# Two attention passes: PSUM banks regrouped into two rings, and another order of the two score matmuls in odd steps

## What was changed

The banks are grouped anew. `score_a` (two banks) and `bank` (one) become `ring`, three banks that tiles A and all users of `bank` take in turn; a table made when the program is built (`ring_plan`) says which bank each user has and whose reading it waits for. `score_b` was two pairs of banks, each for one tile B, and becomes four single banks: CAUSAL tiles B go round all four, DECAYED ones round three, and the fourth holds the second copies of the diagonal blocks of four heads, which ScalarE takes in one activation into a new tile `dups`. In the CAUSAL stage tiles A no longer borrow banks of `score_b`. In odd steps TensorE issues tile B ahead of tile A. ScalarE issues the exponential of a step one step later in its own order, behind the copies of that step. Several pieces of work stand at other steps, and the residual has a tile of its own.

```diff
-SUM_IN_SAME = {8: 0, 12: 1}
-SUM_IN_NEXT = {0: 2, 4: 3}
+SUM_IN_SAME = {10: 0, 14: 1}
+SUM_IN_NEXT = {2: 2, 6: 3}
+FLUSH_AT, HEADS_TURN_AT = 8, 12          # were 6 and 10
+RESULT_TURN_AT, RESULT_AT = (3, 0), (3, 4)   # were (2, 14) and (3, 2)
+VALUES_AT = (3, 10)                      # was (3, 14)
+RING = 3
+BRING = {DECAYED: 3, CAUSAL: 4}
+DUP = 3
...
+def ring_plan(ka, kp, kn):
+    plan, last, slot = {}, [None] * RING, 0
+    for g in range(GROUPS):
+        for u in range(UNITS):
+            if ka and (g, u) == (GROUPS - 1, UNITS - RING):
+                slot += -slot % RING
+            for name in ring_users(ka, kp, kn, g, u) + ([("a", g, u)] if ka else []):
+                plan[name] = slot % RING, last[slot % RING]
+                last[slot % RING] = name
+                slot += 1
+    return plan, last
...
-        score_a = [pb(f"score_a{i}", [P, SEQ]) for i in range(2)]
-        score_b = [pb(f"score_b{i}", [P, 2 * SEQ]) for i in range(2)]
+        ring = [pb(f"ring{i}", [P, SEQ]) for i in range(RING)]
+        score_b = [pb(f"score_b{i}", [P, SEQ]) for i in range(4)]
         heads_sum = pb("heads_sum", [P, SEQ])
-        bank = pb("bank", [P, SEQ])
...
+        def b_bank(grp, u):
+            b, g, par, kind = grp
+            n = 64 * b + UNITS * g + u
+            if kind == CAUSAL:
...
+                return score_b[u % 4], n + 1 - BRING[CAUSAL]
+            near_end = g == 0 and u < 2 and par == 0
+            return score_b[(UNITS * g + u + par) % 3], n - 1 if near_end else n - 2
...
             def score_minus_max(grp, u):
-                wait(pe, b_exped, n - 1)
+                ps, exped = b_bank(grp, u)
+                wait(pe, b_exped, exped)
...
                 if kind == DECAYED:
-                    nc.tensor.matmul(ps[:, SEQ - cut:SEQ], head_rows(par, K_DOWN, h, ROWS)[:, keys],
-                                     head_rows(par, Q_UP, h, ROWS)[:, 0:cut], start=True, stop=True)
-                    nc.tensor.matmul(ps[:, SEQ:2 * SEQ - P * kt], head_rows(par, K_UP, h, ROWS)[:, keys],
-                                     head_rows(par, Q_DOWN, h, ROWS)[:, P * kt:SEQ], start=True, stop=True)\
-                      .then_inc(b_scored, 1)
+                    def own_keys(i):
+                        own = HEADS_PER_GROUP * g + i
+                        return nc.tensor.matmul(score_b[DUP][:, P * i:P * (i + 1)],
+                                                head_rows(par, K_DOWN, own, ROWS)[:, keys],
+                                                head_rows(par, Q_UP, own, ROWS)[:, keys], start=True, stop=True)
+                    if j == 2:
+                        own_keys(0)
+                        own_keys(2).then_inc(dup_even, 1)
+                    if kt > 0:
+                        nc.tensor.matmul(ps[:, 0:P * kt], head_rows(par, K_DOWN, h, ROWS)[:, keys],
+                                         head_rows(par, Q_UP, h, ROWS)[:, 0:P * kt], start=True, stop=True)
+                    last = nc.tensor.matmul(ps[:, P * kt:SEQ], head_rows(par, K_UP, h, ROWS)[:, keys],
+                                            head_rows(par, Q_DOWN, h, ROWS)[:, P * kt:SEQ], start=True, stop=True)
+                    if j == 3:
+                        pe.wait_ge(dup_even, 16 * b + QT * g + kt + 1)
+                        own_keys(1)
+                        last = own_keys(3)
+                    last.then_inc(b_scored, 1)
...
-                        if ka:
-                            score_for_max(b, par, ka, kp, g, u)
+                        if ka and u % 2 == 0:
+                            score_for_max(b, par, ka, g, u, ring[take(("a", g, u))])
                         if now:
                             score_minus_max(now, u)
+                        if ka and u % 2:
+                            score_for_max(b, par, ka, g, u, ring[take(("a", g, u))])
...
+            def exponentials(grp, u):          # ScalarE
...
+                if j == HEADS_PER_GROUP - 1 and kind == DECAYED:
+                    nc.scalar.activation(dups[:, kt, :, :].rearrange("p j q -> p (j q)"), score_b[DUP][:, :], ACT.Exp)
+                nc.scalar.activation(probs[:, u, 0:wide], ps[:, 0:wide], ACT.Exp).then_inc(b_exped, 1)
...
+                        if late:
+                            exponentials(*late)
+                        late = (now, u) if now else None
```

More of the change, by code:

```diff
@@ L103, in scored, with ring_users @@
     return (b, g - 1, par, ka) if ka else None
+def ring_users(ka, kp, kn, g, u):
+    users = []
+    maxed = ka if g else kp
+    if maxed and u == MAX_TURN_AT[maxed]:
+        users.append(("maxt", g))
+    if u == HEADS_TURN_AT and flushed(0, g, 0, ka, kp):
+        users.append(("heads", g))
+    for name, kind, at in (("xt", kn, TURN_AT.get(kn)), ("q", kn, QUERIES_AT.get(kn)),
+                           ("qrot", kn == CAUSAL, QUERIES_TURNED_AT), ("k", kn, KEYS_AT),
+                           ("krot", kn == CAUSAL, KEYS_TURNED_AT), ("oo", kp, RESULT_TURN_AT),
+                           ("y", kp, RESULT_AT), ("v", kn, VALUES_AT)):
+        if kind and (g, u) == at:
+            users.append((name, g))
+    return users
+def ring_plan(ka, kp, kn):
[9 more added lines that the diff above has]
+    return plan, last
 def attention_program(nc, t, decayed, sems, bounded=None):
@@ L221, in max_rows @@
             return near[par][first:first + 3, k, :, :] if k < 2 else far[first:first + 3, k - 2, :, :]
-        score_a = [pb(f"score_a{i}", [P, SEQ]) for i in range(2)]
-        score_b = [pb(f"score_b{i}", [P, 2 * SEQ]) for i in range(2)]
+        ring = [pb(f"ring{i}", [P, SEQ]) for i in range(RING)]
+        ring_bf = [r[:, :].bitcast(BF16) for r in ring]
+        score_b = [pb(f"score_b{i}", [P, SEQ]) for i in range(4)]
         heads_sum = pb("heads_sum", [P, SEQ])
-        bank = pb("bank", [P, SEQ])
[L227 to L235, removed]
+        def b_bank(grp, u):
+            b, g, par, kind = grp
+            n = 64 * b + UNITS * g + u
+            if kind == CAUSAL:
+                if decayed and isinstance(b, int) and b == decayed and g == 0 and u < BRING[CAUSAL]:
+                    return score_b[u % 4], 64 * b
+                return score_b[u % 4], n + 1 - BRING[CAUSAL]
+            near_end = g == 0 and u < 2 and par == 0
+            return score_b[(UNITS * g + u + par) % 3], n - 1 if near_end else n - 2
         sp_passed, dve_passed, pool_passed = sem("sp_passed"), sem("dve_passed"), sem("pool_passed")
@@ L480, in sum_values, with add @@
                     pe.wait_ge(v_taken, b + 1)
[L481 to L484, removed]
-                    for j in range(HEADS_PER_GROUP):
[L486 to L491, removed]
+                here = slice(P * kt, P * (kt + 1))
+                def add(j, queries, moved, start, stop):
+                    return nc.tensor.matmul(heads_sum[32 * j:32 * j + HD + 1, queries],
+                                            values[par][:, kt, HEADS_PER_GROUP * g + j, :], moved,
+                                            start=start, stop=stop)
+                for j in range(HEADS_PER_GROUP):
+                    slot = HEADS_PER_GROUP * kt + j
+                    if kind == DECAYED:
+                        last = add(j, slice(0, SEQ), probs[:, slot, :], kt == 0, False)
+                    else:
+                        last = add(j, slice(P * kt, SEQ), probs[:, slot, 0:SEQ - P * kt], kt == 0, kt == QT - 1)
+                if kind == DECAYED:
+                    for j in range(HEADS_PER_GROUP):
+                        last = add(j, here, dups[:, kt, j, :], False, kt == QT - 1)
                 last.then_inc(pv_done, 1)
@@ L495, in body, with wait_released, take @@
                 p, q = b + 1, b - 1
[L497 to L501, removed]
+                plan, _ = ring_plan(ka, kp, kn)
+                first_kind = DECAYED if decayed else CAUSAL
+                _, left = ring_plan(None, None, first_kind)
+                def wait_released(name, b, kn):
+                    p, q = b + 1, b - 1
+                    if name[0] == "a":
+                        wait(pe, a_maxed, 64 * b + UNITS * name[1] + name[2] + 1)
+                    elif name[0] == "maxt":
+                        wait(pe, maxt_taken, GROUPS * b + name[1])
+                    elif name[0] == "heads":
+                        wait(pe, ot_taken, GROUPS * b + name[1] - 2)
+                    elif name[0] == "xt":
+                        wait(pe, xt_taken, p + 1)
+                    elif name[0] in ("q", "k") and kn == DECAYED:
+                        wait(pe, scaled_ready, 4 * p + (2 if name[0] == "q" else 4))
+                    elif name[0] == "q":
+                        wait(pe, q_taken, p - decayed + 1)
+                    elif name[0] == "k":
+                        wait(pe, k_taken, p - decayed + 1)
+                    elif name[0] == "qrot":
+                        wait(pe, qrot_taken, p - decayed + 1)
+                    elif name[0] == "krot":
```

(60 more changed lines are left out.)

240 lines of the change are left out of this document (115 added, 125 removed).

## The program it belongs to

```python
x = L0_attn_x                                # (16, 512, 128) float32
x = x + layernorm(attention_1(layernorm(x))) # 16 heads of 8, all keys, scores times a decay of |i - j|
x = x + layernorm(ffn(layernorm(x)))

# attention_1: q = x Wq, latent = (x Wk + x Wv) W_down, k = latent W_up_k, v = latent W_up_v
#   attn = softmax(clip(q k' * scale) * decay[i, j]);  out = (attn v) Wo
# ffn: h = x + attention_2(rmsnorm(x));  y = h + experts(rmsnorm(h))
# attention_2: 16 heads of 8, rotary q and k, causal softmax;  experts: top 2 of 8, SwiGLU
```

## Where the time went without the edit

| | before |
|---|---|
| median of 3 runs | 3050.15 us (3039.44 to 3066.84) |
| profiled execution | 3037.35 us, span 3035.6 us |
| PE (TensorE matmul) busy | 2601.4 us, 86% |
| DVE (VectorE) busy | 1998.9 us, 66% |
| ACT (ScalarE) busy | 1637.4 us, 54% |
| POOL (GpSimd) busy | 952.2 us, 31% |
| granted TensorE clock, mean | 0.931 of full speed |

### Its profile

One profiled execution on the slowest core, in us unless ns is written; L12 is line 12 of the kernel. 1 busy time (PEld: TensorE's weight loads), 2 busy tenths in 40 slices (PEclk: granted clock), 3 DMA queues, 4 the chain that ended last, 5 costly groups with the idle time before them and its releaser, 6 DMA issues. The chain is left out here.

```text
span 3035.6 us, 68379 instructions
## 1 busy us (share of the span) xinstructions
PE 2601.4 (86%) x18825; PEld 1386.0 (46%) x18825; DVE 1998.9 (66%) x6708; ACT 1637.4 (54%) x3060; POOL 952.2 (31%) x1798
## 2 busy tenths in 40 slices
PE   3888888888888888877887878885999999999998
PEld 1233222322222332222222222222888888888887
DVE  3787877877777776666666676663655555555554
ACT  1687777777777776565555555553232232232232
POOL 1454444445454444333333333331000100100100
PEclk9999999999999998897678898776999999999999
DMA  4444443334434542243224234223000000000000
GB/s 106 108 110 127 118 102 98 102 97 113 108 99 108 126 99 58 65 92 71 64 68 95 60 77 89 60 54 90 11 11 15 18 10 14 17 10 14 17 10 8
DMA packets 236839, 206.43 MB, mean 68 GB/s; under 512 B 15874, under 2 KB 223442, under 8 KB 236498
## 3 DMA queue, kind: packets, MB, share of 16 engines
q1 hardware_dynamic: 236498, 202.74, 27.0%
HBM read 107.89 MB, written 92.27 MB: 66 GB/s over the span
## 5 line engine op out<-in xcount | busy, mean ns | idle before, releaser
L614 ACT ACTIVATE probs<-score_b 128x640 f32<-128x640 f32 (+4 forms) x2048 | 1113.9, 568 | 645.9 <-PE score_b L469 370.6
L741 DVE CUSTOM_DVE_ANT_0 junk<-score_a,decay 128x512 bf16<-128x512 f32 x1024 | 683.6, 686 | 227.9 <-PE score_a L446 215.6
L446 PE MATMUL score_a<-near 48*128 48x512 bf16 (+3 forms) x1552 | 568.4, 379 | 238.5 <-DVE maxima L741 156.8
L487 PE MATMUL heads_sum<-probs,values 128*9 128x256 f32 (+3 forms) x6144 | 563.3, 472 | 0.1
L1167 ACT ACTIVATE gated<-gate_ps 128x512 f32<-128x512 f32 x384 | 228.6, 599 | 555.6 <-PE gate_ps L1094 454.1
L446 PEld LDWEIGHTS score_a<-near 48*128 48x128 bf16 x1552 | 146.1, 95 | 800.2 <-DVE maxima L741 558.9
L741 DVE CUSTOM_DVE_ANT_0 junk<-score_a,causal 128x128 bf16<-128x128 f32 (+3 forms) x528 | 252.4, 488 | 206.2 <-PE score_a L446 181.7
L469 PE MATMUL score_b<-near 51*128 51x512 bf16 (+3 forms) x1024 | 312.8, 347 | 79.5 <-ACT probs L614 76.5
L1105 PEld LDWEIGHTS down_ps<-w_down,hidden 128*128 128x128 f32 x3072 | 360.2, 192 | 9.5
L1105 PE MATMUL down_ps<-w_down,hidden 128*128 128x128 f32 x3072 | 360.9, 275 | 0.0
L1289 DVE TENSOR_TENSOR hidden<-up_ps,gated 128x512 f32<-128x512 f32 x384 | 262.2, 690 | 141.8 <-PE up_ps L1094 118.1
(11 more groups left out here) (160 smaller groups left out, 2978.1 us busy)
## 6 DMA issues: line engine op xcount, KB each, us to landing
near<-split_terms SPq DMA_DIRECT2D x128, 384.0 KB, 7.7
split_terms<-parts SPq DMA_DIRECT2D x96, 384.0 KB, 3.0
split_terms<-parts SPq DMA_DIRECT2D x96, 256.0 KB, 3.1
far<-split_terms SPq DMA_DIRECT2D x256, 96.0 KB, 2.4
split_terms<-parts SPq DMA_DIRECT2D x96, 128.0 KB, 3.3
x_in<-in_x SPq DMA_DIRECT2D x32, 256.0 KB, 3.3
near<-max_t SPq DMA_DIRECT2D x256, 6.0 KB
kept_x<-y SPq DMA_DIRECT2D x16, 256.0 KB, 2.9
```

The costliest lines, as they stand in the source:

```text
L446: nc.tensor.matmul(ps[:, 0:keys], head_rows(par, Q_UP, h, TERM_ROWS)[:, P * qt:P * (qt + 1)], head_rows(par, K_DOWN, h, TERM_ROWS)[:, 0:ke ...
L487: last = nc.tensor.matmul(heads_sum[32 * j:32 * j + HD + 1, first:end], values[par][:, kt, HEADS_PER_GROUP * g + j, :], probs[:, slot, at: ...
L614: nc.scalar.activation(probs[:, u, 0:wide], score_b[u % 2][:, first:first + wide], ACT.Exp).then_inc(b_exped, 1)
L741: nc.vector.tensor_tensor_reduce(out=junk[:, u % 4, 0:keys], in0=ps[:, 0:keys], in1=table, scale=1.0, scalar=NEG, op0=op, op1=ALU.max, acc ...
```

## Forecast, written ahead of the run

No engine was full; the round trip over shallow buffers between TensorE, ScalarE and VectorE was taken to set the attention steps. Gains of 92 + 82 = 174 us gave 3050 - 175 = 2875 us, range 2760 to 2990 us.

## Timing with the edit

Change in run time: +1.1%.

| | before | after |
|---|---|---|
| median (runs beside each other, 4 of each) | 3045.28 us | 3080.7 us (3059.26 to 3093.5) |
| ratio of after to before, 95% interval | | 1.011 (1.0074 to 1.0145): slower by 1.1%, clear of the noise, but within the 2% that count as the same |
| span of the profiled execution | 3035.6 us | 3057.5 us |
| DECAYED stage in it | 1116.2 us | 1198.7 us |
| CAUSAL stage in it | 921.7 us | 849.6 us |

The account below looks back on a forecast made before the run.

Parts of the forecast that it names:

- The DECAYED stage was to gain 92 us: DECAYED attention: TensorE running a step further ahead with tiles A and B returns two fifths of slack, 0.09 us a step.
- The forecast's floor for a step: Attention stages: least step time, DECAYED 0.83 us by VectorE or 0.84 us by ScalarE, CAUSAL 0.59 us by VectorE.
- the slack of which the forecast took shares: Attention steps: time above the floor; about two fifths of the DECAYED and a quarter of the CAUSAL was to return.
- Sharing the three banks, the forecast's rival: Tiles A's ring: turns and projections stall TensorE 0.4 us each, about 190 us; half the gain fails, 3153 us; slower 0.11.
- The 43 us of extra exponentials: ScalarE: five 512-wide exponentials for every four 640-wide, 0.745 against 0.703 us a step, some 43 us over 1024 steps.
- The CAUSAL stage was to gain 82 us: CAUSAL attention: a quarter of the slack comes back, 0.08 us a step over 1024 steps.
- more tiles B ahead: CAUSAL attention: TensorE runs two steps further ahead with tile B, for which ScalarE waits; stage gain 82 us.
- The experts were to keep their time: Experts' stage: no change in time expected.

## Review

### Why the prediction was wrong

The forecast was 2875 us, 175 us faster; measured were 3080.7 us, 1.1% slower than the kernel before, which is the same within 2%; the forecast gave that a chance of 0.09. The main cause is one part of the change that the forecast passed over: the four sums of values in a group moved from the first step of each round of four to the third. In the profiled executions the DECAYED stage, the first attention, went from 1116.2 to 1198.7 us, the cost of that move less what the rest of the change gained. With the sums alone put back, and the copy and the turning of their result that follow them, it took 1053.3 us and the kernel 2969.2 us; with the sums at the first step of a round but later than the change put them, 1061.6 and 2935.7 us; with the sums at the fourth step, 1102.3 and 2960.7 us. So the third step costs 96 to 145 us of the stage, whether the others come earlier or later.

Step by step:

- **The DECAYED stage was to gain 92 us, and lost 82.5 us. This is the step that failed.** It was argued from the depth of the buffers and from engines that are not full, and the moved sums were put at nothing, without a reason. The rest of the change does bring a gain of the kind that was claimed: with the sums put back the stage is 63 us faster than before, against the 92 us forecast. But the sum holds TensorE for 1.26 us, and its place decides what the others do meanwhile. At the end of a round's third step it stands ahead of the fourth tile B and the second copies. ScalarE then waits (69.3 us in 600 us ahead of the second copies, 48.6 us ahead of the maxima), has two exponentials in a row to do afterwards, and TensorE waits for these in the next round before it can start the next sum (30.2 us in 600 us, ahead of the second copies). VectorE, which gets no tile A in the meantime, took 2.07 us on average from the round's third tile A to the fourth. At the end of the first or the fourth step ScalarE has those two exponentials to do while TensorE sums, and these two waits were 6.6 and 5.6 us, or 7.3 and 16.0 us. Its wait ahead of the ordinary exponentials grew instead (24.0 us, then 70.5 or 74.1 us), but while TensorE sums it is busy for 83 to 86% of the time instead of 56%. That the stage is decided by the place in the round is shown by the three runs; the order in which the engines starve each other is read from the trace.
- **The forecast's floor for a step left out TensorE.** It took the largest of VectorE's and ScalarE's busy time, 0.84 us a step in the DECAYED stage and 0.59 us in the CAUSAL one. By the same rows TensorE was busy for 453/550 x 1.073 = 0.88 us and 329/400 x 0.909 = 0.75 us a step. A busy TensorE isn't one at its peak, so this is no hard floor, but the slack of which the forecast took shares was smaller than it said. After the change it was busy for 0.96 us a DECAYED step, with the sums put back for 521.4/593 = 0.88 us.
- **TensorE's clock added to it.** In the DECAYED stretch of 600 to 1150 us the granted clock averaged 0.97 of 2.4 GHz before and 0.91 after. Counted from 100 us on, the clock stood at its lower level, 1.2 GHz, for 48 us of the stage before, for 180 us after, and for 55 us with the sums put back. So most of it comes with the sums' place. (In the first 100 us it stood there for another 65 us after the change and 58 us with the sums put back, and not at all before.) What share of the 82.5 us it makes up wasn't measured apart. An estimate of the most that it can be: a sum took 1.26 us at the full clock and 2.32 us at the lower level (between 300 and 900 us), so if TensorE had been the limit in all of the extra 132 us, they would have cost 132 x (1 - 1.26/2.32) = 60 us.
- **Sharing the three banks, the forecast's rival, isn't the cause.** The way to a slower kernel that the forecast named was that turns and projections hold banks of the tiles A. With a bank of their own for them, and two for the tiles A as before, the kernel took 3281.9 us. Nor is it the separate second copies in a ring of three banks (with 640-wide tiles B in two pairs of banks again 3212.3 us), the order of odd steps (undone: 3060.4 us, with 23 us less in the stage) or the neighbourhood of sums and projections (projections moved away: the stage stayed at 1200.1 us).
- **The 43 us of extra exponentials were oversized.** The sum took five of 0.596 us for four of 0.703 us. After the change both kinds keep ScalarE busy for (275.5 + 75.4)/512 = 0.685 us a step, against 379.0/559 = 0.678 us: 7 us over 1024 steps. Exponentials that follow each other overlap: four of 0.595 us each by their mean took 2.09 us in a row, some 0.10 us less at each joint ((4 x 0.595 - 2.09)/3). The Trainium skill, "ScalarE: Activation LUTs", section "What ACT_TABLE_LOAD costs", states an overlap of about 93 ns for activations back to back; this trace agrees.
- **The CAUSAL stage was to gain 82 us and gained 72.1 us.** The size came near, but the forecast's reason, more tiles B ahead, isn't shown. The same code took 870.4 us in another profile, a gain of 51 us, and with the sums put back only 17 us were left (904.6 us). With the sums at the same place in the round, but four steps later, it was 52 us again (870.1 us). So here later sums seem to help, or the old steps to hurt the new rings; why wasn't tried.
- **The experts were to keep their time, and lost 19.7 us, though not a line of them was changed.** At five turns of their loop VectorE stood still for about 3 us. With 464 instructions of VectorE that never run put ahead of them, the experts took 943.1 us again, as the 942.6 us of before. The cause is where VectorE's code lies: the change had put 48 more instructions into it ahead of the experts. With this undone the kernel was still 1.0056 (1.0029 to 1.0083) of before.

So the profiled execution adds up: +82.5 for the place of the sums less what the rest of the change gave, -72.1 in the CAUSAL stage, +19.7 for VectorE's code, -8.2 between the stages, 21.9 us in all.

### What to carry to other kernels

When engines take turns over a round of steps, look where the long blocks of the busiest engine stand in that round before counting on deeper buffers: here 1.3 us of TensorE in the wrong one of four steps cost 96 to 145 us in a stage in which the rest of the change brought 63 us. A small table of constants in a diff can be its largest part: put such constants back alone, first. And read a change stage by stage, the unchanged stages too, since the totals can hide +82, -72 and +20 us.

### What the runs showed of the hardware

- The turn of a loop can cost VectorE 3 us or nothing, by where its code lies: 3.22 us of idle time in which it waited for nothing that the profile shows after a shift of 48 instructions, 0.47 us, a wait for TensorE, after a shift of 512. The Trainium skill, "Advanced Engine Details and Errata", section "ISA Cache", states a cache of two lines of 256 instructions. The return of the time at a shift of twice 256 fits that; the size of the lines itself is shown by no run here.
- Four exponentials of 128x512 in a row took 2.09 us, though one is recorded with 0.595 us; the timeline's row of the kernel after:

```profile
644.63 2.09 ACT L703 ACTIVATE probs<-score_b 128x512 f32<-128x512 f32 x4
```

- TensorE's clock fell right after a wait: TensorE stood idle for 2.14 us at 627.5 us of the kernel after, while VectorE waited for x to be loaded, and the granted clock of 629 to 632 us averaged 0.58, with the lower level, 1.2 GHz, in most of that stretch.
